# Two transformer blocks with routed experts: the second attention's first queries spread by selector products, and one layer norm moved to GpSimd

### What is the reference?

```python
x = x + tanh(g_xattn[0]) * xattn0(norm(x), ctx)   # 16 heads of 64, causal
x = x + tanh(g_ffn[0])   * ffn0(norm(x))          # 8 experts of 256 (SiLU), top 2 of 12
x = x + tanh(g_xattn[1]) * xattn1(norm(x), ctx)   # 16 heads of 8, with biases
x = x + tanh(g_ffn[1])   * ffn1(norm(x))          # 8 routed experts of 64, top 2, and 2 shared
# norm(x) = (x - mean(x)) / sqrt(var(x) + 1e-5)
# xattn1: q = norm(x) @ Wq.T + bq; softmax(q @ k.T / sqrt(8)) @ v, then @ Wo.T + bo
# ffn1:   silu(x @ w1) * (x @ w3) @ w2, times the gate of the expert
```

### Which lines change?

- The first half's queries no longer pass through DRAM: `spread_queries(0, i)` makes them by eight selector products inside the expert loop, and ScalarE (i = 0, 2) and VectorE (i = 1, 3) copy them into `q1s`. The order of the ring and of the slots follows from it.
- More of the second attention is hooked into the expert loop: both halves of the scores of sequences 0 and 1, their maxima and shifts, and `turned1` of sequence 0. The work after the loop is reordered on TensorE, VectorE and ScalarE; the twelve dummy products (`fill_wait`) are gone.
- ScalarE takes a one-column Exp after the expert loop, and a one-column Silu before the last outputs are copied.
- The splitting of the last stage's weights is hooked in two sequences later.
- `normed(3, 0)` is made by GpSimd, in two operations over 128x512, where VectorE made it in four over 128x128.
- In the last stage the final `spread_gates` stands ahead of `expert1(8)`, and the slots of hidden units and of the sum follow the new order.

```diff
...
         uses += {0: [("y0", 1, 0)], 1: [("y0", 1, 1)], 4: [("t", 1, 1)], 5: [("l", 0, 1)], 10: [("t", 2, 0), ("q1", 0)],
-                 13: [("a", 0, 0), ("a", 0, 1)], 14: [("a", 1, 0), ("a", 1, 1)], 15: [("m", 0)]}.get(n, [])
-    uses += [("a", 2, 0), ("a", 2, 1), ("w", 0), ("t", 2, 1), ("m", 1), ("q1", 1), ("o", 0), ("m", 2)]
-    uses += [("p", i) for i in range(4)]
-    for b in range(3, B):
+                 11: [("p", 0, 0), ("p", 0, 1)], 12: [("p", 0, 2), ("p", 0, 3), ("a", 0, 0), ("a", 0, 1)],
+                 13: [("a", 1, 0), ("a", 1, 1), ("m", 0)],
+                 14: [("a", 2, 0), ("a", 2, 1), ("a", 3, 0), ("a", 3, 1)], 15: [("m", 1)]}.get(n, [])
+    uses += [("o", 0), ("t", 2, 1), ("o", 1), ("m", 2), ("q1", 1)]
+    uses += [("p", 1, i) for i in range(4)] + [("m", 3)]
+    for b in range(4, B):
...
 
-SPARE = [("s", 0, 0), ("s", 0, 1), ("t", 0, 0)]
-AREAS = [("s", 1, 0), ("s", 1, 1), ("t", 0, 1)]
-for seq in range(1, B):
+SPARE = [("s", 0, 0), ("s", 0, 1), ("s", 1, 0), ("s", 1, 1)]
+AREAS = [("t", 0, 0), ("t", 0, 1), ("s", 2, 0), ("t", 1, 0), ("t", 1, 1), ("s", 2, 1)]
+for seq in range(2, B):
...
             if b < HB:
-                eng.wait_ge(q_moved[b // 2], 16)
+                eng.wait_ge(placed, 2)
+                eng.wait_ge(placed_too, 2)
             else:
-                eng.wait_ge(placed, 4)
+                eng.wait_ge(placed, 6)
...
             sp.dma_start(f1_w2[:], f1w2.rearrange("e p n -> p e n")).then_inc(in_f1w2, 16)
-            sp.wait_ge(q1_his, 1)
-            send_heads(q_dram, 0, q1_hi[:], q_sent)
-            send_heads(q_dram, 1, q1_hi[:], q_sent)
-            sp.wait_ge(q1_los, 1)
-            send_heads(q_dram, 2, q1_lo[:], q_sent)
-            sp.wait_ge(q_sent, 48)
-            for w in range(2):
-                tok = slice(2 * P * w, 2 * P * (w + 1))
-                place_heads(q1s[:, :, tok], q_dram[:, :, tok], q_moved[w])
...
                                 ).then_inc(rstds, 1)
+
+            def normed(n, h):
+                wide = lambda ap: ap.unsqueeze(2).to_broadcast([P, HB, P])
+                pool.wait_ge(rstds, nth(n, h))
+                link(pool, "pool", g.tensor_tensor(xn[:, seqs(h), :], x_sb[:, seqs(h), :], wide(mv[:, seqs(h), 0]), ALU.subtract))
+                g.tensor_tensor(xn[:, seqs(h), :], xn[:, seqs(h), :], wide(rstd[:, seqs(h)]), ALU.mult
+                                ).then_inc(normed_, HB)
...
             rstd_of(2, 1)
-            hooks = {0: [lambda: add_bias(2, 1)], 2: [lambda: split_f1(0), lambda: split_f1(1)],
-                     3: [lambda: split_f1(2), lambda: split_f1(3)], 7: [lambda: rstd_of(3, 0)]}
+            hooks = {0: [lambda: add_bias(2, 1)], 4: [lambda: split_f1(0), lambda: split_f1(1)],
+                     5: [lambda: split_f1(2), lambda: split_f1(3)], 7: [lambda: rstd_of(3, 0)]}
...
                     normalise1(b - 2)
+            normed(3, 0)
...
                 if h:
-                    act.wait_ge(q_sent, 48)
+                    wait_full(act, ("p", 0, 3))
...
 
-            def place_queries(i):
-                name = ("p", i)
+            def place_queries(h, i):
+                name = ("p", h, i)
                 wait_full(act, name)
-                sc.activation(q1s[:, i, half(1)], ring(name), ACT.Copy).then_inc(placed, 1)
+                sc.activation(q1s[:, i, half(h)], ring(name), ACT.Copy).then_inc(placed, 1)
...
                 exp0(u, 1)
-            hooks = {4: [lambda: xnT_hi_copy(1, 1)],
+            hooks = {4: [lambda: xnT_hi_copy(1, 1)], 5: [select_rows],
                      6: [lambda: values1(0, 0), lambda: values1(0, 1)], 7: [lambda: values1(0, 2), lambda: values1(0, 3)],
-                     8: [lambda: values1(1, 0), lambda: values1(1, 1)], 9: [lambda: values1(1, 2), lambda: values1(1, 3)], 10: [lambda: xnT_hi_copy(2, 0)], 11: [lambda: queries1(0)], 12: [select_rows]}
+                     8: [lambda: values1(1, 0), lambda: values1(1, 1)], 9: [lambda: values1(1, 2), lambda: values1(1, 3)], 10: [lambda: xnT_hi_copy(2, 0)], 11: [lambda: queries1(0)],
+                     12: [lambda: place_queries(0, 0), lambda: place_queries(0, 2)]}
...
                     hook()
+
+            sc.activation(spare[:], tanh_g[:, 0:1], ACT.Exp)
             exp1(0, 0)
             exp1(0, 1)
-            xnT_hi_copy(2, 1)
-            queries1(1)
-            copy_outputs(0)
             exp1(1, 0)
             exp1(1, 1)
+            copy_outputs(0)
+            xnT_hi_copy(2, 1)
+            copy_outputs(1)
+            queries1(1)
+            exp1(2, 0)
             for i in range(4):
-                place_queries(i)
-            hooks = {2: [lambda: split_f1(0), lambda: split_f1(1)], 3: [lambda: split_f1(2), lambda: split_f1(3)]}
-            for b in range(2, B):
+                place_queries(1, i)
+            exp1(2, 1)
+            hooks = {4: [lambda: split_f1(0), lambda: split_f1(1)], 5: [lambda: split_f1(2), lambda: split_f1(3)]}
+            for b in range(3, B):
                 for hook in hooks.get(b, ()):
                     hook()
-                if 2 < b < B - 1:
+                if 3 < b < B - 1:
...
                 exp1(b, 0)
                 exp1(b, 1)
             copy_outputs(B - 3)
+            sc.activation(spare[:], tanh_g[:, 0:1], ACT.Silu)
...
 
+            def place_queries(i):
+                name = ("p", 0, i)
+                wait_full(dve, name)
+                v.tensor_copy(q1s[:, i, half(0)], ring(name)).then_inc(placed_too, 1)
+
...
                      6: [lambda: route_gates(0, 1)], 7: [lambda: stats_of_sum(0)], 8: [lambda: normed(2, 0)],
-                     9: [lambda: xnT_lo_copy(2, 0), lambda: queries1(0)], 12: [lambda: max1(0, 0)],
-                     13: [lambda: max1(0, 1)], 14: [lambda: shift1(0)]}
+                     9: [lambda: xnT_lo_copy(2, 0), lambda: queries1(0)], 10: [lambda: place_queries(1)],
+                     11: [lambda: place_queries(3), lambda: max1(0, 0), lambda: max1(0, 1)],
+                     12: [lambda: shift1(0), lambda: max1(1, 0)], 13: [lambda: max1(1, 1)], 14: [lambda: shift1(1)]}
...
             stats_of_sum(1)
-            max1(1, 0)
+            max1(2, 0)
             normed(2, 1)
-            max1(1, 1)
+            max1(2, 1)
             xnT_lo_copy(2, 1)
-            shift1(1)
-            max1(2, 0)
+            normalise1(0)
+            shift1(2)
+            max1(3, 0)
             queries1(1)
-            max1(2, 1)
+            max1(3, 1)
             mid = {7: [lambda: residual(1, 0, 0), lambda: residual(1, 0, 1),
                                                        lambda: stats_after(3, 0)]}
-            late = {7: [lambda: normed(3, 0)]}
-            for b in range(2, B):
+            for b in range(3, B):
...
                 normalise1(b - 2)
-                for hook in late.get(b, ()):
-                    hook()
...
 
-            def spread_queries(i):
-                name = ("p", i)
+            def spread_queries(h, i):
+                name = ("p", h, i)
                 bank = take(name)
                 pe.wait_ge(pairs_done, 1)
-                pe.wait_ge(q1_los, 2)
+                pe.wait_ge(q1_los, h + 1)
...
             hooks = {0: [lambda: output0(1, 0)], 1: [lambda: output0(1, 1)], 4: [lambda: xn_transposes(1, 1)],
-                     5: [lambda: logits(0, 1)], 10: [lambda: xn_transposes(2, 0)], 14: [lambda: scores1(0, 1)],
-                     15: [lambda: maxima1(0), lambda: scores1(1, 0)]}
-            mid = {10: [lambda: queries1(0)], 13: [lambda: scores1(0, 0)]}
+                     5: [lambda: logits(0, 1)], 10: [lambda: xn_transposes(2, 0)],
+                     12: [lambda: spread_queries(0, 2), lambda: spread_queries(0, 3)], 13: [lambda: scores1(0, 1)],
+                     14: [lambda: scores1(1, 0)],
+                     15: [lambda: turned1(0, 0), lambda: turned1(0, 1), lambda: maxima1(1)]}
+            mid = {10: [lambda: queries1(0)], 11: [lambda: spread_queries(0, 0), lambda: spread_queries(0, 1)],
+                   12: [lambda: scores1(0, 0)], 13: [lambda: maxima1(0)], 14: [lambda: scores1(1, 1)]}
...
                 expert0(n)
-            scores1(1, 1)
-            turned1(0, 0)
-            turned1(0, 1)
-            fill_wait(0)
-            xn_transposes(2, 1)
-            maxima1(1)
-            scores1(2, 0)
-            scores1(2, 1)
-            queries1(1)
-            outputs1(0)
             turned1(1, 0)
             turned1(1, 1)
-            maxima1(2)
+            values_of(0)
+            scores1(2, 0)
+            sums_of(0)
             scores1(3, 0)
             scores1(3, 1)
-            spread_queries(0)
-            spread_queries(1)
+            scores1(2, 1)
+            xn_transposes(2, 1)
+            outputs1(1)
+            maxima1(2)
+            queries1(1)
             turned1(2, 0)
-            spread_queries(2)
             turned1(2, 1)
-            spread_queries(3)
```

(43 more changed lines are left out.)

### Where does the old version spend its time?

How to read it: one execution, slowest core, us unless ns; L and a number is a source line. 1 busy time by engine, 2 the same in 40 slices (tenths; PEclk the granted TensorE clock), 3 DMA queues, 4 the chain that set the end, 5 groups by cost and what they waited for, 6 DMA issues and landing times.

```text
span 270.6 us, 7171 instructions
## 1 busy us (share of the span) xinstructions
PE 248.9 (92%) x2914; PEld 209.5 (77%) x2914; DVE 187.1 (69%) x487; ACT 115.9 (43%) x199; POOL 72.3 (27%) x92
## 2 busy tenths in 40 slices
PE   8879899999999999989999999997999988879993
PEld 2558688878898888768999998986677867757882
DVE  1537788967464998897256695366777985879753
ACT  2565355554441555413134445433269644421310
POOL 3255383445433633340010112000306013111000
PEclk9999999999999999999999999999599988999998
DMA  7519600040000000087670000610000000000011
GB/s 201 187 58 251 193 4 4 2 119 4 0 2 2 1 2 2 2 271 274 261 256 1 2 0 0 212 62 4 0 2 2 2 2 2 2 2 2 0 39 39
DMA packets 13232, 16.74 MB, mean 62 GB/s; under 512 B 2064, under 2 KB 10640, under 8 KB 13072
## 3 DMA queue, kind: packets, MB, share of 16 engines
q1 hardware_dynamic: 13056, 16.03, 18.6%
q10 hardware_dynamic: 144, 0.26, 0.5%
HBM read 12.62 MB, written 3.67 MB: 60 GB/s over the span
## 4 chain that ended last, share of the span: by engine, by line
PE 75%; DVE 12%; issue 4%; ACT 3%; DMA 2%; POOL 1%; DVEq 0%; SPq 0%; POOLq 0%
PE OC L1176 11%; PE MB L1026 6%; PE OC L1119 6%; PE MB L1136 5%; PE SP L1097 5%; PE TP L1106 5%; PE MB L1028 4%; PE MB L1027 4%; PE MB L1267 3%; PE TP L1315 3%; PE OC L1125 2%; PE MB L1274 2%; PE SP L1026 2%; PE SP L1028 2%; PE SP L1027 2%
## 5 line engine op out<-in xcount | busy, mean ns | idle before, releaser
L409 POOL TENSOR_TENSOR S_sb<-S_sb,nmax 128x512 f32<-128x512 f32 x32 | 33.2, 1039 | 39.0 <-DVE nmax L742 39.0
L839 DVE SCALAR_TENSOR_TENSOR x_sb<-OC,gate,x_sb 128x128 f32<-128x128 f32 x64 | 18.0, 344 | 22.6 <-PE OC L1176 22.5
L1176 PEld LDWEIGHTS OC<-f_w,hid 128*128 128x128 f32 x256 | 30.9, 192 | 1.4
L733 DVE TENSOR_TENSOR S_sb<-SP,maskb 128x512 f32<-128x512 f32 x32 | 21.9, 686 | 14.3 <-PE SP L1097 14.2
L1176 PE MATMUL OC<-f_w,hid 128*128 128x128 f32 x256 | 31.4, 276 | 0.0
L742 DVE TENSOR_REDUCE nmax<-S_sb 128x4 f32<-128x512 f32 x32 | 22.0, 686 | 1.1
L525 ACT ACTIVATE PT<-TP 128x512 f32<-128x512 f32 x32 | 19.0, 593 | 7.1 <-PE TP L1106 7.1
L1106 PE MATMUL TP<-id_sb,S_sb 128*128 128x128 f32 x128 | 19.5, 275 | 1.8 <-POOL S_sb L409 1.8
L1119 PE MATMUL OC<-PT,arena_f 128*32 128x128 f32 x512 | 17.7, 275 | 3.6 <-issue 2.9
L509 ACT ACTIVATE arena_f<-MB 128x512 f32<-128x512 f32 x16 | 9.6, 598 | 24.6 <-PE MB L1028 24.1
L501 ACT ACTIVATE arena_f<-MB 128x512 f32<-128x512 f32 x16 | 9.6, 598 | 23.2 <-PE MB L1028 22.4
(11 more groups left out here) (202 smaller groups left out, 591.2 us busy)
## 6 DMA issues: line engine op xcount, KB each, us to landing
k_dram<-f_r SPq DMA_DIRECT2D x4, 512.0 KB, 8.7
arena_f<-in_zeros SPq DMA_DIRECT2D x1, 2048.0 KB, 8.5
arena_r<-k_dram SPq DMA_DIRECT2D x1, 2048.0 KB, 7.9
w_raw<-in_w SPq DMA_DIRECT2D x4, 384.0 KB, 4.1
ew_raw<-in_f0w SPq DMA_DIRECT2D x1, 1024.0 KB, 8.2
f_w<-in_f0w SPq DMA_DIRECT2D x1, 1024.0 KB, 11.0
arena_r<-q_dram SPq DMA_DIRECT2D x2, 512.0 KB, 4.2
ew_raw<-in_f1w SPq DMA_DIRECT2D x1, 640.0 KB, 9.7
```

The lines of the kernel that those rows point to most:

```text
L409: g.tensor_tensor(S_sb[:, b], S_sb[:, b], nmax[:, b].unsqueeze(2).to_broadcast([P, H4, P]), ALU.add).then_inc(shifted, 1)
L733: v.tensor_tensor(S_sb[:, b].rearrange("p (r a) k -> p r a k", r=2), SP[:, :, 2 * P * b:2 * P * (b + 1)].rearrange("p r (a k) -> p r a k", ...
L1176: ins = mm(OC[:, n % 2, batch(t)], hid[:, n % 2, c, batch(t)], f0_w2[:, e, c, :], start=(c == 0), stop=(c == 1))
```

### How fast was the old version?

| | |
|---|---|
| time, median of 2 runs | 271.34 us (270.36 to 272.33) |
| profiled execution | 272.4 us, span 270.6 us |
| mean granted TensorE clock | 0.978 |
| TensorE busy (products, weight loads) | 248.9 us (92%), 209.5 us (77%) |
| VectorE, ScalarE, GpSimd busy | 187.1 us (69%), 115.9 us (43%), 72.3 us (27%) |
| chain that ended last, by engine | TensorE 75%, VectorE 12%, issue 4%, ScalarE 3%, DMA 2%, GpSimd 1% |

### What was predicted before the run?

TensorE was taken to bound the kernel up to about 186 us, VectorE from about 200 us. The terms 3.9 - 3.1 - 2.8 + 1.2 = -0.8 us gave 270.5 us from 271.34, range 267.3 to 273.3.

### Faster or slower?

The kernel now needs 3.0% more time.

| | before | changed |
|---|---|---|
| time, median | 273.65 us (269.48 to 274.79, 10 runs) | 279.7 us (277.0 to 284.32, and one of 472.4; 11 runs) |
| ratio to before, 95% interval | | 1.0304 (1.0244 to 1.0364) |
| span of the traced execution | 270.6 us | 282.0 us (traced again, below) |
| mean granted TensorE clock in it | 0.978 | 0.932 |

The change made the kernel slower: the medians lie 6.05 us (2.2%) apart. The ratio in the table is larger, as it compares only the faster executions of each kernel, those within 1.5% of its fastest (four of the ten before).

The account below looks back on a forecast made before the run.

Parts of the forecast that it names:

- The expert loop, which TensorE bounds, ends 3.9 us later: Expert loop: eight query products (1.84 us), scores, turned halves and a transposition of maxima added on TensorE, costing 3.9 us.
- Two row maxima, one shift of the queries and 2.8 us of VectorE's idle time: Behind the loop: maxima and shift leave VectorE's work, saving 3.1 us; queued scores and turns fill 2.8 us of idleness.
- The twelve dummy products filled a wait: Behind the expert loop: removing the dummy products on TensorE was counted as nothing, since they filled a wait.
- poor stretch: From 190 to 200 us: clock 0.66, VectorE busy only 7.19 us; queued scores and turns should fill 2.8 us idle.
- GpSimd's norm makes the chain 1.2 us longer: Tail: two GpSimd operations need 2.5 us where four on VectorE took 1.30 us, so the chain grows by 1.2 us.
- The rival: the loop's new waits stall TensorE for 2 us: Expert loop: 2 us TensorE stall, half of VectorE's idle time regained, about 274 us; slower by over 2% given 0.05.

### Why was the prediction wrong?

The kernel was forecast at 270.5 us, 0.8 us under the 271.34 us of the first measurement, in a range of 267.3 to 273.3. It took 279.7 us where the kernel before, measured beside it, took 273.65 us (ratio 1.0304, 1.0244 to 1.0364).

**The main cause is the granted clock of TensorE.** In the trace of the changed kernel it falls to half (1.2 GHz) at about 202.5 us, in the second attention, and stays there for 30 us; with the norm put back on VectorE, for 24 us. Before, the two half-clock stretches there were 7 and 3 us long. At half clock a sequence of the attention takes 6.27 us where it took 3.85: TensorE, which kept step with VectorE at full clock (busy 9.44 us of the ten from 210 to 220 us in the kernel before), becomes the bound. From the fourth sequence to the last that is 7.2 us (23.15 against 15.96 us), and in an execution with sixteen dummy products added, in which the clock held there, the same stretch took 15.47 us. The single executions say the same; here are six of the 21 of the kernel before, six of the 12 of the changed one, and all four of a variant (mean granted clock, span in us):

| | clock, span of single executions |
|---|---|
| before | 1.000, 266.4; 0.993, 267.1; 0.985, 268.9; 0.979, 270.1; 0.967, 271.5; 0.959, 273.0 |
| changed | 0.967, 275.2; 0.960, 276.8; 0.955, 277.4; 0.949, 279.5; 0.942, 279.8; 0.932, 282.0 |
| changed, with 16 dummy products, norm on VectorE | 0.998, 269.5; 0.974, 274.4; 0.962, 276.8; 0.944, 279.4 |

A straight line through the 21 executions of the kernel before (three chips) gives 266.4 us at full clock and 1.7 us more for each hundredth of clock lost; one through 12 of the changed kernel gives 268.5 us (an extrapolation, as none was over 0.967) and 2.0 us. With the median clocks, 0.978 and 0.955, that is 270.1 and 277.6 us. Of the 7.5 us between them about 2 are there at full clock, and about 5.5 are lost clock. The split is an estimate. The variant in the last line of the table, near full clock, took 269.5 us; less the 1.1 us that its dummy products add, and with the 1.2 us of GpSimd's norm, it would be 3 us above the kernel before. And at the one mean clock that both kernels reached, 0.967, the changed one took 275.2 us and the kernel before 271.5 to 272.3 us. So either the same time at half clock costs more in the new order, as the two slopes say, or a part of the difference is not clock; the runs do not tell these apart.

Point by point:

- *The expert loop, which TensorE bounds, ends 3.9 us later.* It did: with some part of the change in each, six traces of the new order end it at 188.9 to 190.2 us, mean 189.5, two of the old at 186.4 and 185.8 (start of VectorE's last addition). That is 3.4 us. The term was right to half a microsecond.
- *Two row maxima, one shift of the queries and 2.8 us of VectorE's idle time come out of the work behind the loop, where VectorE sets the pace: a gain of 5.9 us.* This is the step that failed. From the end of the loop to the start of the last shift the kernel before took 34.1 us, the changed one 37.4: a loss of 3.3 instead of a gain of 5.9. The gain needed VectorE to stay the bound, and at half clock TensorE was. Where the clock held (the two executions with sixteen dummy products) the stretch took 30.7 us, a gain of 3.4, or 4.5 without the 1.1 us that those products put on the chain (7.24 us between the shifts of the third and fourth sequence instead of 6.13). Part of that gain is clock as well, as the kernel before spent 7 us of its 34.1 at half clock. So even the undisturbed size was over-estimated, by at least 1.4 us; at full clock in both kernels, where the new order is 2 to 3 us slower with 3.4 us from the loop and 1.2 us from the norm, the gain comes to 1.4 to 2.5 us, an estimate from these differences. The rest is the clock.
- *The twelve dummy products filled a wait; nothing is counted for them.* This was most likely wrong. With eleven of the twelve taken from the kernel before, and nothing else changed, it took 275.83 us instead of 271.87 by the medians (269.44 to 276.09 in four executions against 268.07 to 274.1 in seven), mean clock 0.961 in three of the four. In its trace the clock came back at 198.3 us, nearly as before (197.3), but fell again from 201.7 to 211.9 us, where the kernel before held it. The prediction named the clock of 0.66 from 190 to 200 us as a poor stretch that the change would fill, and did not ask what holds the clock behind it. That the missing dummies are what lowers it in the new order is not shown: sixteen put back at other places held it in two of eight executions.
- *GpSimd's norm makes the chain 1.2 us longer.* It did, 2.7 us instead of 1.5. But it seems to cost more: all four traces with it (leaving out that of 472.4 us) have a further stretch at half clock of about 7 us in the last stage (253.7 to 260.5 us in the changed kernel), none of the four traces with VectorE's norm has one. Two executions that both held the clock in the attention, one with each norm, differ by 3.2 us of span. With the norm back on VectorE the kernel took 277.22 us. Why the clock falls some 16 us after the norm is open.
- *The rival: the loop's new waits stall TensorE for 2 us.* They didn't; TensorE is busy for all of the 19 us from 170 to 189 us, in which the new work of the loop lies. The true rival, a clock that falls later and stays low, was not among those named.

The Trainium skill, "TensorE: Matmul & The Clock Gate", Part 1, says that the throttled state is the default and that activity releases it. This case's traces agree in that the half clock begins behind a stretch in which TensorE waited here and there (3.1 us busy of 4 from 193 to 197 us, 3.8 of 5 from 197 to 202), and that a burst of full-array products was followed by full clock at once (0.50 up to 209.8 us, 1.00 after it). They do not agree for what follows in the changed kernel: from 212 to 233 us TensorE was busy without a gap, with products over 32 rows or 32 columns of the array for the most part, and the clock stayed at 0.50. Here the measurement decides. With eight dummy products of 256 columns and eight of 512 put into the waits beforehand, two of eight executions had a mean clock of 0.985 and 0.998, the other six 0.944 to 0.974.

What stays open: what exactly makes the clock fall at 202.5 us in one execution and not in another of the same kernel, and so whether a cheap order of this work exists that holds it. Putting the second half's query products between the turned halves again, as they had been before the change, made it worse (286.21 us). A burst of sixteen full products behind the fall brought the clock back in its trace and left the median at 280.29 us.

### What carries over to other kernels?

Before moving or deleting anything on TensorE, read the granted clock by window, and treat each place where it falls and comes back as a state that the rest of the kernel depends on: ask what ran just before it fell or came back, and whether that is still there afterwards. A stretch of small products that keeps step with another engine at full clock is a hidden second bound; price it at half clock too (here 6.27 us against 3.85) and put that case into the range. Dummy products that seem only to fill a wait may be the ones that hold the clock, and an edit that frees idle time on one engine is worth nothing if another loses its clock over it. A trace shows one execution; read the clocks of the others before taking it for the kernel.

### What did the runs show of the hardware?

- Executions of one and the same kernel on the same chip differ in the clock that they get: 0.967 to 1.000 for the kernel before, and their spans follow it, 272.3 to 266.4 us.
- In the changed kernel the half clock held from 202.5 to 233.1 us, and from 209 us on TensorE was busy in every one of these microseconds. In the kernel before with eleven of the twelve dummies taken out it held for 10 us in the second attention (201.7 to 211.9 us) and came back with TensorE at work of the same kind.
- GpSimd took 1.04 us for each of the norm's two operations over 128x512, one operand of each spread along the innermost dimension, where the bias addition of the same size took 1.27 us. The estimate of 2.5 us for the two was thus 0.4 us too high, and GpSimd's product for the outputs, which stands ahead of them on that engine (0.45 us), made up for it.
- One execution of the changed kernel took 472.4 us, with products about as long as at half clock from the first to the last (expert products 449 ns instead of 276), while its clock row read 1.00; the cause was not found.
